# A transformer layer on eight cores: the last heads' projections split in three parts a chunk, the first loads without a stop, and the first token tile of z loaded during the gate and up stage

## The diff under test

It has three parts.

- In heads 12 to 14, whose lists hold two projection units a chunk, the 32 matmuls of these two are issued in three runs: 11 after the first two score tiles (and pv), 5 of the first unit and 6 of the second after the other two score tiles, 10 after the first part of tp. Before, one whole unit stood after the second and one after the third of these places.
- The identity and the mask tiles are loaded into the buffer of token tile 3 (XS4[3]) and no longer into that of weight load 3. So weight load 3 has no wait, and the load of token tile 3 has one, on the copies that read the identity and the masks. VectorE's statistics of token tile 2 come after the normalising of tile 1 and the casts of weight loads 2 and 3, no longer ahead of them.
- Of z of the first token tile, the first 32 of 44 hidden tiles are loaded by four DMAs into unused parts of CF, once 40 hidden tiles are written and while gate and up run. Tiles 32 to 39 are still loaded into AT after the last matmul that reads it, and the last four as before.

```diff
--- before.py
+++ after.py
@@ -90,9 +90,15 @@
             if i >= 1:
                 parts[1].insert(0, ("nm", i - 1))
                 parts[2].append(("tp", i - 1, 0))
-            for part in parts:
+            for p, part in enumerate(parts):
                 out += part
                 slot += 1
+                if n == 2 * NCH:
+
+                    a, b = todo[2 * c:2 * c + 2]
+                    out += ([("mm", a, 0, 11)], [("mm", a, 11, 16), ("mm", b, 0, 6)],
+                            [("mm", b, 6, 16)])[p]
+                    continue
                 while used < slot * n // 12:
                     out.append(todo[used])
                     used += 1
@@ -118,6 +124,8 @@
 for _s in LEAD + HEADS:
     if _s[0] in ("qk", "v", "pv"):
         UN[_s] = len(UN) + 1
+    elif _s[0] == "mm" and _s[3] == NKE:
+        UN[_s[1]] = len(UN) + 1
 
 
 LOADS = [("v", 0, q) for q in range(4)] + [("q", 0), ("k", 0), ("q", 1), ("k", 1)]
@@ -284,7 +292,8 @@
         z_rdy, z_w = sem("z_rdy"), sems("z_w", 2)
 
         wd_ld, wd_cd, wd_ca, wd_fr = sems("wd_ld", 4), sem("wd_cd"), sem("wd_ca"), sem("wd_fr")
-        sd_ld, zz_ld, z0_ld, d_mm = sem("sd_ld"), sems("zz_ld", 3), sem("z0_ld"), sem("d_mm")
+        sd_ld, zz_ld, d_mm = sem("sd_ld"), sems("zz_ld", 3), sem("d_mm")
+        z0_ld, z1_ld = sem("z0_ld"), sem("z1_ld")
         yc, yh, y_w = sem("yc"), sem("yh"), sem("y_w")
         y_ld, x1_ld = sems("y_ld", 2), sems("x1_ld", 2)
         f_va, f_lv, f_rs, f_nm = sem("f_va"), sem("f_lv"), sem("f_rs"), sem("f_nm")
@@ -328,6 +337,11 @@
         def y0_sb(st):
             return CF[:, (st % 2) * 2048:(st % 2) * 2048 + 1024]
 
+        def z0_ap(kt, n):
+
+            lo = (kt // 8) * 4096 + 1024 + (kt % 8) * P
+            return CF.bitcast(BF16)[:, lo:lo + n * P]
+
         def zz_ap(st):
             return AT[:, (st % 3) * 6144:(st % 3) * 6144 + NHT * P]
 
@@ -343,13 +357,15 @@
         def sync_program(e):
             e.dma_start(sgv_t, sgv_d).then_inc(c_sg, 16)
             e.dma_start(suv_t, suv_d).then_inc(c_sg, 16)
-            e.dma_start(CFs(3)[:, 0:P], ident_d).then_inc(c_id, 16)
-            e.dma_start(CFs(3)[:, P:2 * P], maskq_d[0:P, 0:P]).then_inc(c_mk, 16)
-            e.dma_start(CFs(3)[:, 2 * P:3 * P], maskq_d[0:P, C:C + P]).then_inc(c_mk, 16)
+            e.dma_start(XS4[3][:, 0:P], ident_d).then_inc(c_id, 16)
+            e.dma_start(XS4[3][:, P:2 * P], maskq_d[0:P, 0:P]).then_inc(c_mk, 16)
+            e.dma_start(XS4[3][:, 2 * P:3 * P], maskq_d[0:P, C:C + P]).then_inc(c_mk, 16)
             for kind, i in FIRST:
                 if kind == "w":
                     sync_weight(e, i)
                 else:
+                    if i == 3:
+                        e.wait_ge(const_rdy, 3)
                     if i >= 4:
                         e.wait_ge(a_hn, i - 3)
                     e.dma_start(XS4[i % 4], x0_d[rows(i), :]).then_inc(x_ld[i % 4], 16)
@@ -386,11 +402,14 @@
             e.dma_start(sdb_half, sd_d[:, 0:1024].partition_broadcast(P)).then_inc(sd_ld, 16)
             for g in range(4, 8):
                 sync_wd(e, g)
-            e.wait_ge(u_mm, NHT)
             for par in range(2):
                 e.wait_ge(z_w[par], 16 * 20)
-            e.dma_start(zz_ap(0)[:, 0:40 * P].rearrange("p (k c) -> p k c", c=P),
-                        zT_d[0, :, 0:40, :]).then_inc(z0_ld, 16)
+            for q in range(4):
+                e.dma_start(z0_ap(8 * q, 8).rearrange("p (k c) -> p k c", c=P),
+                            zT_d[0, :, 8 * q:8 * q + 8, :]).then_inc(z0_ld, 16)
+            e.wait_ge(u_mm, NHT)
+            e.dma_start(zz_ap(0)[:, 32 * P:40 * P].rearrange("p (k c) -> p k c", c=P),
+                        zT_d[0, :, 32:40, :]).then_inc(z1_ld, 16)
             for par in range(2):
                 e.wait_ge(z_w[par], 16 * (NHT // 2))
             e.dma_start(zz_ap(0)[:, 40 * P:].rearrange("p (k c) -> p k c", c=P),
@@ -429,9 +448,7 @@
 
         def sync_weight(e, i):
             x = LOADS[i]
-            if i == 3:
-                e.wait_ge(const_rdy, 3)
-            elif i >= 4:
+            if i >= 4:
                 e.wait_ge(w_cast, i - 3)
             if x[0] == "o":
                 e.dma_start(CFs(i % 4), woutT_d[rows(x[1]), :]).then_inc(w_ld[i % 4], 16)
@@ -547,9 +564,9 @@
             e.memset(m128_t, -128.0)
             dve_ln_stats(e, 0)
             e.wait_ge(c_id, 16)
-            e.tensor_copy(IDB[:], CFs(3)[:, 0:P]).then_inc(const_rdy, 1)
+            e.tensor_copy(IDB[:], XS4[3][:, 0:P]).then_inc(const_rdy, 1)
             for st in range(NST):
-                if st + 1 < NST:
+                if st + 1 < NST and st != 1:
                     dve_ln_stats(e, st + 1)
                 c = BN[st % 2]
                 e.wait_ge(a_rs, st + 1)
@@ -562,9 +579,11 @@
                                 ).then_inc(a_hn, 1)
                 if st == 0:
                     e.wait_ge(c_mk, 32)
-                    e.tensor_copy(MK[:], CFs(3)[:, P:3 * P]).then_inc(const_rdy, 1)
+                    e.tensor_copy(MK[:], XS4[3][:, P:3 * P]).then_inc(const_rdy, 1)
                 for i in FIRST_CAST.get(st, []):
                     dve_cast(e, LOADS[i])
+                if st == 1:
+                    dve_ln_stats(e, 2)
             dve_heads(e)
             dve_out(e)
             dve_ffn(e)
@@ -787,6 +806,8 @@
                     act_exp(e, *s[1:])
                 elif s in UN:
                     act_unit(e, s)
+                elif s[0] == "mm" and s[3] == NKE:
+                    act_unit(e, s[1])
             act_out(e)
             act_ffn(e)
             act_down(e)
@@ -919,6 +940,8 @@
                     pe_tp(e, s[1], s[2])
                 elif s in UN:
                     pe_unit(e, s)
+                elif s[0] == "mm":
+                    pe_unit(e, *s[1:])
             pe_out(e)
             pe_ffn(e)
             pe_down(e)
@@ -934,10 +957,10 @@
                                       HN[st % 2][:, lo:lo + P], IDB[:])
                 ins.then_inc(lt_mm, 1)
 
-        def pe_unit(e, s):
+        def pe_unit(e, s, lo=0, hi=NKE):
             u = UN[s]
             o = ps1[:, (u % 2) * 512:(u % 2) * 512 + 512]
-            if u >= 3:
+            if u >= 3 and lo == 0:
                 e.wait_ge(un_ev, u - 2)
             if s[0] == "qk":
                 h, kind, q = s[1:]
@@ -945,7 +968,7 @@
                 e.wait_ge(w_cast, LOAD[("qk"[kind], h)] + 1)
                 if h == 0:
                     e.wait_ge(lt_ev, 8 * q + 8)
-                for k in range(NKE):
+                for k in range(lo, hi):
                     ins = e.matmul(o, w[:, k * P:(k + 1) * P], h1T(k, q * 512, 512),
                                    start=(k == 0), stop=(k == NKE - 1))
             elif s[0] == "v":
@@ -958,7 +981,8 @@
                                    start=(k == 0), stop=(k == NKE - 1))
             else:
                 ins = pe_pv(e, s[1], o)
-            ins.then_inc(un_mm, 1)
+            if hi == NKE:
+                ins.then_inc(un_mm, 1)
 
         def pe_scores(e, h, c, t):
             j = 4 * h + c
@@ -1093,7 +1117,7 @@
             for i in range(2 * NST):
                 nh, st = divmod(i, NST)
                 if i == 0:
-                    e.wait_ge(z0_ld, 16)
+                    e.wait_ge(z0_ld, 64)
                 else:
                     e.wait_ge(zz_ld[i % 3], 16 * (i // 3 + 1))
                 if i >= 2:
@@ -1102,13 +1126,15 @@
                     if st == 0 and j % 4 == 0:
                         e.wait_ge(wd_ca, nh * NWG + j // 4 + 1)
                         e.wait_ge(wd_cd, nh * NWG + j // 4 + 1)
+                    if i == 0 and kt == 32:
+                        e.wait_ge(z1_ld, 16)
                     if i == 0 and kt == 40:
                         e.wait_ge(zz_ld[0], 16)
+                    z = z0_ap(kt, 1) if i == 0 and kt < 32 else zz_ap(i)[:, kt * P:(kt + 1) * P]
                     for n in range(2):
-                        lo = (i % 3) * 6144 + kt * P
                         ins = e.matmul(
                             ps0[:, (st % 2) * 1024 + n * 512:(st % 2) * 1024 + (n + 1) * 512],
-                            AT[:, lo:lo + P], wd_ap(kt)[:, n * 512:(n + 1) * 512],
+                            z, wd_ap(kt)[:, n * 512:(n + 1) * 512],
                             start=(j == 0), stop=(j == NHT - 1))
                     if i == NST - 1 and j % 4 == 3 and j < NHT - 1:
                         ins.then_inc(wd_fr, 1)
```

## What the kernel has to compute

```python
# attention: 16 heads of 128, window 512 (a query sees its own chunk of 512 and the one before)
qkv = einsum('bse,fe->bsf', layernorm(x), w_qkv)
scores = einsum('bhnid,bhnjd->bhnij', qc, kc) * scale
scores = where(band & (kv_global >= 0), scores, finfo.min)
attn = einsum('bhnij,bhnjd->bhnid', softmax(scores), vc)
x = x + layernorm(einsum('bse,fe->bsf', attn, w_out))
# feed-forward: HID = 5632, W = (wq - 128) * scale of its row
gate = silu(qlinear(h, wq_gate, s_gate)); up = qlinear(h, wq_up, s_up)   # h = layernorm(x)
x = x + layernorm(qlinear(gate * up, wq_down, s_down))
```

## Baseline

| what | value |
|---|---|
| time, median of 3 | 3110.67 us |
| lowest and highest | 3083.14 and 3584.15 us |
| the profiled execution: its own time, its span | 3108.85 us, 3107.3 us |
| TensorE (PE) busy | 3001.5 us, 97% of the span |
| VectorE (DVE), ScalarE (ACT) busy | 1018.0 us (33%), 642.6 us (21%) |
| chain that ended last | PE 95%, DMA 2%, DVE 2% |
| cores 0, 1 and 4 to 7 | spans 3074.1 to 3080.3 us, granted clock 0.993 to 0.994 |
| cores 2 and 3 | spans 3107.3 and 3104.0 us, granted clock 0.983 and 0.984 |

### Its profile

How to read it: one execution, slowest core, us unless ns; L and a number is a source line. 1 busy time by engine, 2 the same in 40 slices (tenths; PEclk the granted TensorE clock), 3 DMA queues, 4 the chain that set the end, 5 groups by cost and what they waited for, 6 DMA issues and landing times.

```text
span 3107.3 us, 39345 instructions; the slowest of 8 cores (3074.1 to 3107.3 us)
## 1 busy us (share of the span) xinstructions
PE 3001.5 (97%) x15520; PEld 1431.6 (46%) x15520; DVE 1018.0 (33%) x1624; ACT 642.6 (21%) x1099; POOL 119.8 (4%) x172
## 2 busy tenths in 40 slices
PE   4999999999988999999999999999999999999997
PEld 2445555555544444444444444444444444444443
DVE  5434444454456566311211220221111111123333
ACT  2333333333334131100000000000001110032111
POOL 0000000000000000000000000000000000000000
PEclk9889999999999999999999999999999999999998
DMA  8431132132155542201111110110121152245654
GB/s 257 125 87 55 47 92 63 38 99 57 38 173 162 177 153 115 69 14 48 48 39 30 45 44 21 48 48 24 38 75 48 52 174 102 102 155 211 212 210 152
DMA packets 170627, 291.14 MB, mean 94 GB/s; under 512 B 7632, under 2 KB 130000, under 8 KB 156112
## 3 DMA queue, kind: packets, MB, share of 16 engines
q1 hardware_dynamic: 152016, 215.74, 22.0%
q0 software_dynamic: 18432, 72.89, 7.4%
HBM read 215.72 MB, written 72.88 MB: 93 GB/s over the span
## 4 chain that ended last, share of the span: by engine, by line
PE 95%; DMA 2%; DVE 2%; issue 1%; ACT 1%; SPq 0%; DVEq 0%; ACTq 0%; POOL 0%; POOLq 0%
PE ps L1057 39%; PE ps L1109 20%; PE ps L949 15%; PE ps L957 7%; PE ps L1043 7%; PE ps L1000 2%; PE ps L1011 2%; PE ps L981 1%; ACT PR L824 1%; DMA XS<-x 1%; PE ps L1024 0%; PE ps L933 0%; DMA CF<-wqkvT 0%; DVE STT L600 0%; DMA V<-x 0%
## 5 line engine op out<-in xcount | busy, mean ns | idle before, releaser
L1057 PE MATMUL ps<-AT,BB 128*128 128x512 bf16 x5376 | 1161.0, 379 | 0.0
L1057 PEld LDWEIGHTS ps<-AT,BB 128*128 128x128 bf16 x5376 | 526.0, 98 | 634.3
L949 PE MATMUL ps<-AT,WQK 128*128 128x512 bf16 x2048 | 475.9, 387 | 0.0
L1109 PE MATMUL ps<-BB,AT 128*128 128x512 bf16 x2048 | 449.8, 380 | 7.4 <-DMA AT<-zTs 7.4
L684 DVE SCALAR_TENSOR_TENSOR SM<-ps,STT,SM 128x2048 bf16<-128x2048 f32 x44 | 103.4, 2351 | 926.6 <-PE ps L1057 926.6
L1109 PEld LDWEIGHTS ps<-BB,AT 128*128 128x128 bf16 x2048 | 201.0, 98 | 251.1 <-issue 11.1
L866 ACT ACTIVATE SM<-ps,STT 128x2048 bf16<-128x2048 f32 x44 | 86.6, 1967 | 1094.6 <-PE ps L1057 1094.6
L949 PEld LDWEIGHTS ps<-AT,WQK 128*128 128x128 bf16 x2048 | 198.5, 99 | 226.0 <-issue 39.5
L957 PE MATMUL ps<-WV,AT 128*128 128x512 bf16 x1024 | 245.2, 395 | 0.4 <-ACT AT L779 0.4
L600 DVE TENSOR_REDUCE STT<-ps 128x1 f32<-128x640 f32 (+4 forms) x256 | 178.2, 736 | 154.8 <-PE ps L985 91.9
L1043 PE MATMUL ps<-BB,AT 128*128 128x512 bf16 x1024 | 223.5, 379 | 1.0 <-ACT AT L811 1.0
(11 more groups left out here) (87 smaller groups left out, 1643.3 us busy)
## 6 DMA issues: line engine op xcount, KB each, us to landing
CF<-wqkvT SPq DMA_DIRECT2D x48, 1024.0 KB, 11.8
AT<-zTs SPq DMA_DIRECT2D x31, 1408.0 KB, 9.2
zTs<-SM POOLq DMA_DIRECT2D x44, 512.0 KB, 4.8
CF<-woutT SPq DMA_DIRECT2D x16, 1024.0 KB, 7.4
CF<-x SPq DMA_DIRECT2D x16, 1024.0 KB, 6.6
x1s<-CF POOLq DMA_DIRECT2D x16, 1024.0 KB, 4.1
CF<-x1s SPq DMA_DIRECT2D x16, 1024.0 KB, 6.9
out<-CF POOLq DMA_DIRECT2D x32, 512.0 KB, 4.3
```

Of the source, the lines that this page charges most:

```text
L949: ins = e.matmul(o, w[:, k * P:(k + 1) * P], h1T(k, q * 512, 512), start=(k == 0), stop=(k == NKE - 1))
L1057: return e.matmul((ps1 if up else ps0)[:, n * 512:(n + 1) * 512], w[:, lo:lo + P], h1T(k, n * 512, 512), start=(k == 0), stop=(k == NKE - 1))
L1109: ins = e.matmul(ps0[:, (st % 2) * 1024 + n * 512:(st % 2) * 1024 + (n + 1) * 512], AT[:, lo:lo + P], wd_ap(kt)[:, n * 512:(n + 1) * 512], ...
```

## Forecast, written ahead of the run

TensorE, busy for 97% of the span, was taken to bound the kernel, so only its gaps could be won: 15 + 2 + 4 = 21 us off 3110.67, about 3090. Leaning to that over 3062, it said 3084 us, 3056 to 3100.

## Measured

The kernel now needs 1.0% less time.

| | before | after |
|---|---|---|
| median of 22 runs each | 3110.72 us | 3086.3 us |
| lowest | 3082.97 us | 3056.11 us |
| ratio of the times, 95% interval | | 0.990, 0.9868 to 0.9933 |
| profiled execution: its own time, its span | 3108.85 us, 3107.3 us | 3088.23 us, 3086.7 us |
| profiled cores at full clock, mean span | 3077.0 us (0, 1, 4 to 7) | 3052.0 us (0 to 3) |

The medians hold runs in which some cores had a lower clock; the ratio leaves out those more than 1.5% above the fastest of the same kernel, and all that follows compares cores at the same clock.

The account below looks back on a forecast made before the run.

Parts of the forecast that it names:

- 15 us off, nearly all of the waits of the score tiles: Heads 12 to 14: 11 matmuls ahead of the third and fourth score tiles cover nearly all 15.1 us of waits; 15 us off.
- The first loads give 2 us: Start of the kernel: the first v unit runs earlier, but TensorE waits again for token tile 4; 2 us off.
- The prediction's own argument against a gain: First loads: the stop hides little, with DMA engines 0.99 busy; token tile 4 still arrives behind the same megabytes.
- z gives 5 us, and 1 is taken back: 4 us: Start of down: the 7.4 us wait for z shrinks by 5 us; last weight groups and second token tile may cost 1.
- The sum: Whole kernel: 15 for the heads, 2 for the first loads, 4 for z, 21 us off 3110.67.
- two cases: Whole kernel: about 3090 us if cores 2 and 3 keep their lower clock, about 3062 if not; the former was favoured.
- If the lower clock of cores 2 and 3 falls away, 3062: Whole kernel: the other cores end 27 us sooner, so without the lower clock on these two the time is about 3062 us.
- A denser TensorE gets the lower clock for longer: Cores 2 and 3: strongest way to slower, 27 us lost twice, about 3125 us; slower by over 2% had chance 0.02.

## Afterwards

### Why the prediction was right, and what it left out

- **The main cause.** The gain is that of heads 12 to 14: 151.0 to 130.6 us over eight cores. With that part alone in the old kernel the cores at full clock took 3058.6 us where they had taken 3078.7, and with it alone taken out of the new one 3075.6 where the new one takes 3053.1. Before the change nothing but pv stood between the first two score tiles and the third, so TensorE waited there for VectorE's maximum and ScalarE's exponential; 11 matmuls at this place, 2.4 us, cover nearly all of that. The dose bears it out: with 0, 5, 11 and 16 matmuls there the three heads took 151.0, 140.5, 130.6 and 127.3 us, though in these kernels what stands behind the fourth score tile changes with it.
- **"15 us off, nearly all of the waits of the score tiles."** Right as far as it went: all waits in the three heads fell from 19.6 to 5.5 us on a core at full clock, by 14.1. But the stretch fell by 21.7 us on that core, and by 20.4 on the mean of eight. What the sum left out is above all a term for the clock. Before, the granted clock fell to 0.50 after three of the waits on that core, and the unit behind took 4.59 to 5.30 us in place of 3.62; that cost 5.1 us there and 3.8 on the mean core. After the change it stayed at 1.00 through the stretch on every core. The last 2.4 us on that core are for the most part the ends of runs of matmuls that a wait breaks off, where a matmul counts 0.38 us of busy time in place of 0.22 (about 2.1 us for 13 waits fewer, an estimate). The row that told of the clock was at hand: it was 0.98 in the 148 us of these heads in the profile before, about 3 us. The Trainium skill's page "TensorE: Matmul & The Clock Gate", section "HAM oscillation — how this bites in real kernels", tells of a loop whose matmuls are in each pass shorter than the wait behind them, so that each pass starts at the slow clock. This trace agrees in kind, by those 5.30 us, but here the waits are the shorter part and not every one of them was followed by the slow clock.
- **"The first loads give 2 us."** They give nothing that the runs show: q and k of head 0 start at 61.1 and 63.1 us in two kernels with the old loads and at 60.0 to 62.8 us in four with the new ones. The prediction's own argument against a gain held, and its 2 us had no row behind them. The DMA engines were 0.97 busy or more from 8 to 30 us in the two profiled cores; the first v unit ran 8.7 us sooner, and TensorE then waited for token tile 4 all the longer (4.8 us in place of 3.7, means of eight cores). The row that the prediction read as the arrival of tile 4, at 52.32 us, is that of tile 5: tile 4 is normalised only behind tile 5's statistics, which started at 50.7 us before and 51.5 after, again means.
- **"z gives 5 us, and 1 is taken back: 4 us."** From the last gate and up matmul to the first of down passed 6.7 us before and 3.4 after, 3.3 less; a wait of 3.1 us on VectorE's last product stays, longer than the 2.35 us of the product itself. Nothing was taken back: from the first to the last matmul of down passed 609.4 us before and 609.1 us after, means of the cores at full clock. With the heads' part taken out, the loads and z together gave 3.1 us, about as much as this.
- **The sum.** 21 us were forecast; the cores at full clock gained 25.0 us in the profiles (20.5 in heads 12 to 14, 3.1 up to the start of down, 0.8 in the start, which is within its scatter). The 5 us more of the heads, most of them the clock's, outweigh the 2 us of the loads that did not come and the 1 us too much for z. The two parts measured apart give 20.1 and 3.1 us, 23.2 in sum; the 2 us to 25 are not settled, as the changed kernel was timed apart from the two and the cores of one profile start q and k up to 8 us apart. That the median of 3086.3 us came so close to the forecast of 3084 is in part luck: 3084 stood between two cases, 3090 with the lower clock on some cores and 3062 without it, and the size of the gain was 4 us off.
- **"If the lower clock of cores 2 and 3 falls away, 3062."** It did not go away, and the runs show no tie of it to the change: in the new profile cores 4 to 7 had it, in the same stretch (0.81 from 130 to 222 us), and it cost the same, heads 0 to 11 taking 674.0 to 674.4 us on them, 673.9 and 674.3 us on cores 2 and 3 before and 662.5 us on the others. The new kernel's times with all cores at full clock, 3056.1 to 3060.0 us in 9 of 22 runs, answer to the 3062 of that sentence; the kernel before had 9 of 22 at 3083.0 to 3086.1 us.
- **"A denser TensorE gets the lower clock for longer."** Nothing shows it: heads 0 to 11 at the lower clock took 673.9 and 674.3 us before, 674.0 to 674.4 after. That four cores had it in place of two is one profile of each kernel.

### What to carry to other kernels

Where a pipeline written by hand has less filler in some stages than in others, put what there is right ahead of the instruction that waits for the longest chain, here the third score tile: with a whole unit moved to that place and the next one left bare, the stage took 127.3 us, and with the units cut in three even parts 130.6. Count a wait on TensorE twice: for its own length and, where the granted clock of the stretch is below 1.00, for the slower matmuls behind it (14.1 us of waits and 3.4 to 5.1 us of clock here). Loads that were issued sooner gained nothing here, where the DMA engines were full and the same bytes stood ahead of the tile that TensorE waited for next. And before a row is put down to a tile, count the tiles: that of tile 5 was read as that of tile 4.

### What was not expected of the hardware

The clock fell after waits as short as 1.6 us, but not after all of them: with five matmuls at the first place, two waits of 1.60 us on one core, each ahead of the same score tiles and 16 matmuls, were followed by units of 3.62 and 5.30 us. In the kernel before, all cores have the same three waits of 2.57, 2.68 and 2.68 us, and the clock fell after all three on cores 5 and 6 and after the first and the third alone on the six others. So how long the wait is does not settle it; what else does was not tried.
